# Layer 0's attention stream: probabilities turned by pairs of 64-row transposes

### What does this kernel compute?

```python
# self
scores = jnp.einsum('bhqd,bhkd->bhqk', Q, K) / dk ** 0.5
scores = jnp.where(causal, scores, -jnp.inf)
probs = jax.nn.softmax(scores, axis=-1)
attn = jnp.einsum('bhqk,bhkd->bhqd', probs, V)
...
# cross
qk = jnp.einsum('bhdq,bhdl->bhql', qh, kh) * scale
sm = jax.nn.softmax(qk, axis=-1)
ret = jnp.einsum('bhql,bhdl->bhdq', sm, vh)
```

### What does the change do?

Each 128 x 128 block is turned as two blocks of 64 rows, both with the transpose operation: the upper 64 query rows go to bank 0 of `psT`, the lower 64 to bank 1, and the two are issued one behind the other for all blocks of both heads. The second head was turned before by products with the identity. A bank now holds half the queries of both heads instead of all queries of one head; ScalarE copies bank 0 and VectorE bank 1, each into strips of 64 columns of both heads. TensorE waits for both copies of the slot before ahead of the whole turn, and both banks are signalled at its end.

```diff
+Q2 = P // 2
...
+        def halved(t, a):
+
+            w = plan.width(t)
+            pair = PT[:, (t // 2) % 2, 2 * (t % 2):2 * (t % 2) + 2, 0:w].rearrange("p u (m a c) -> p u m a c", a=2, c=Q2)
+            return pair[:, :, :, a, :], psT[:, a, 0:w].rearrange("p (u m c) -> p u m c", u=2, c=Q2)
...
             def turn(t):
                 pe.wait_ge(s["normed"], t + 1)
-                blocks = (((0, 0, 0), (1, 0, P), (1, 1, 2 * P)) if plan.kind(t) == "self"
-                          else tuple((qt, kt, kt * S + qt * P) for qt in range(2) for kt in range(2)))
+                blocks = ((0, 0), (1, 0), (1, 1)) if plan.kind(t) == "self" else ((0, 0), (1, 0), (0, 1), (1, 1))
+                need(pe, s["copied_a"], t)
+                need(pe, s["copied_v"], t)
                 for u in range(2):
-                    need(pe, s["copied_a" if u == 0 else "copied_v"], t)
-                    for qt, kt, at in blocks:
-                        p = Pr[:, t % 4, 2 * u + qt, kt * P:(kt + 1) * P]
-                        if u == 0:
-                            last = nc.tensor.transpose(psT[:, u, at:at + P], p, c["ident"])
-                        else:
-                            last = nc.tensor.matmul(psT[:, u, at:at + P], p, c["ident"], start=True, stop=True)
-                    last.then_inc(s["turned"], 1)
+                    for m, (qt, kt) in enumerate(blocks):
+                        at = (u * len(blocks) + m) * Q2
+                        for a in range(2):
+                            rows = slice(a * Q2, (a + 1) * Q2)
+                            last = nc.tensor.transpose(psT[:, a, at:at + Q2],
+                                                       Pr[rows, t % 4, 2 * u + qt, kt * P:(kt + 1) * P],
+                                                       c["ident"][rows, rows])
+                            if u == 1 and m == len(blocks) - 1:
+                                last.then_inc(s["turned"], 1)
...
-                w = plan.width(t)
-                nc.vector.tensor_copy(PT[:, i % 2, 2 * (t % 2) + 1, 0:w], psT[:, 1, 0:w]).then_inc(s["copied_v"], 1)
+                nc.vector.tensor_copy(*halved(t, 1)).then_inc(s["copied_v"], 1)
...
-                w = plan.width(t)
-                nc.scalar.activation(PT[:, i % 2, 2 * (t % 2), 0:w], psT[:, 0, 0:w], ACT.Copy).then_inc(s["copied_a"], 1)
+                nc.scalar.activation(*halved(t, 0), ACT.Copy).then_inc(s["copied_a"], 1)
```

More of the change, by code:

```diff
@@ L4 @@
 from contextlib import ExitStack
+import itertools
 F32 = mybir.dt.float32
@@ L438, in layer_0 @@
         block = stack.enter_context(nc.Block())
-        def group_of(t):
-            return t // 2
+        def halved(t, a):
+            w = plan.width(t)
+            pair = PT[:, (t // 2) % 2, 2 * (t % 2):2 * (t % 2) + 2, 0:w].rearrange("p u (m a c) -> p u m a c", a=2, c=Q2)
+            return pair[:, :, :, a, :], psT[:, a, 0:w].rearrange("p (u m c) -> p u m c", u=2, c=Q2)
         @block.tensor
```

### What does the profiler show before the change?

The page is one execution under the profiler, slowest core; times in us unless marked ns, Lnnn a source line. Parts: engine busy times, 40 slices in busy tenths (PEclk is TensorE's granted clock), DMA queues, the critical chain, the costliest instruction groups (busy, mean ns, idle before and its releaser), DMA issues. The chain is left out here.

```text
span 853.1 us, 18300 instructions
## 1 busy us (share of the span) xinstructions
PE 770.9 (90%) x5840; PEld 487.7 (57%) x5840; DVE 612.0 (72%) x2058; ACT 462.9 (54%) x1485; POOL 425.0 (50%) x424
## 2 busy tenths in 40 slices
PE   6999989897969999999999999999796699999944
PEld 3766666665844444555555555788575555555523
DVE  1667787796776777888888888342355678888856
ACT  2477887574431000888888888200233387776734
POOL 4355565562004566656666665100640178888840
PEclk9999999999979999999999999999896599999976
DMA  9500000000003666300000000150268422222225
GB/s 324 190 2 2 2 2 1 2 2 1 1 13 98 168 167 161 99 2 1 2 2 1 2 1 1 70 245 25 77 246 218 140 63 80 73 79 72 74 72 182
DMA packets 32237, 63.17 MB, mean 74 GB/s; under 512 B 6592, under 2 KB 21068, under 8 KB 31280
## 3 DMA queue, kind: packets, MB, share of 16 engines
q1 hardware_dynamic: 20704, 41.40, 15.1%
q0 software_dynamic: 4896, 11.95, 4.5%
q10 hardware_dynamic: 6544, 8.67, 3.8%
HBM read 41.01 MB, written 9.84 MB: 60 GB/s over the span
## 5 line engine op out<-in xcount | busy, mean ns | idle before, releaser
L1428 ACT ACTIVATE a_room<-a_room,a_nm 128x257 f32<-128x257 f32 x256 | 127.2, 499 | 100.7 <-DVE a_nm L1265 99.9
L1470 POOL TENSOR_TENSOR a_room<-a_room,a_rd 128x1024 f32<-128x1024 f32 x64 | 121.2, 1893 | 65.9 <-DVE a_rd L1273 65.5
L1265 DVE CUSTOM_DVE_ANT_0 a_room<-a_ps,table,NSK 128x256 f32<-128x256 f32 x256 | 107.8, 477 | 0.4 <-PE a_ps L1123 0.4
L836 ACT ACTIVATE l_Pr<-l_Sm,l_nm 128x128 f32<-128x128 f32 (+1 forms) x192 | 88.3, 461 | 33.0 <-DVE l_nm L656 18.9
L922 POOL TENSOR_TENSOR l_Pr<-l_Pr,l_rd 128x256 f32<-128x256 f32 (+1 forms) x80 | 81.9, 1041 | 46.8 <-DVE l_rd L670 46.6
L1123 PEld LDWEIGHTS a_ps<-room 64*128 64x128 f32 x512 | 44.1, 186 | 53.2 <-issue 48.5
L1123 PE MATMUL a_ps<-room 64*128 64x256 f32 x512 | 72.3, 402 | 0.5 <-DVE a_nm L1265 0.5
L1245 DVE SCALAR_TENSOR_TENSOR a_room<-a_ps,BQK,table 128x512 f32<-128x512 f32 x80 | 56.4, 746 | 20.5 <-PE a_ps L1204 20.5
L1138 PE MATMUL a_ps<-table,a_room 128*128 128x128 f32 x512 | 69.7, 279 | 1.1 <-ACT a_room L1437 1.1
L1204 PE MATMUL a_ps<-a_room,W 128*128 128x512 f32 x160 | 69.6, 592 | 0.0
L1151 PE MATMUL a_psO<-a_room,room 128*64 128x512 f32 x256 | 68.8, 617 | 0.0
(11 more groups left out here) (333 smaller groups left out, 1790.3 us busy)
## 6 DMA issues: line engine op xcount, KB each, us to landing
room<-a_room SPq DMA_DIRECT2D x96, 64.0 KB, 2.1
room<-a_room ACTq DMA_DIRECT2D x96, 64.0 KB, 2.1
room<-in_w_in SPq DMA_DIRECT2D x1, 6144.0 KB, 18.3
room<-in_c_in SPq DMA_DIRECT2D x1, 4096.0 KB
room<-pairs SPq DMA_DIRECT2D x8, 512.0 KB, 7.8
W<-in_w SPq DMA_DIRECT2D x1, 3072.0 KB, 12.7
room<-in_w_out SPq DMA_DIRECT2D x1, 3072.0 KB, 21.1
W<-in_wo SPq DMA_DIRECT2D x1, 2048.0 KB, 8.3
```

The lines of the kernel that those rows point to most:

```text
L836: nc.scalar.activation(Pr[:, t % 4, n, 0:n_keys], Sm[:, t % 2, n, 0:n_keys], ACT.Exp, bias=nm[:, t % 2, n:n + 1], scale=-1.0, accum_out=de ...
L1265: nc.vector.tensor_tensor_reduce(out=Sm[:, t % 2, n, 0:S], in0=psS(t)[:, n // 2, n % 2, :], in1=c["window"][:, n % 2, :], scale=-1.0, scal ...
L1428: nc.scalar.activation(Pr[:, t % 4, n, :], Sm[:, t % 2, n, :], ACT.Exp, bias=nm[:, t % 2, n:n + 1], scale=-1.0, accum_out=den[:, t % 2, n: ...
L1470: pool.tensor_tensor(p, p, rd[:, t % 2, :].unsqueeze(2).to_broadcast([P, 4, S]), ALU.mult).then_inc(normed, 1)
```

### How long did it take before?

| | |
|---|---|
| median of three runs | 850.3 us (850.22 to 851.81) |
| span of the profiled execution | 853.1 us |
| TensorE matmul busy | 770.9 us, 90% |
| VectorE busy | 612.0 us, 72% |
| ScalarE busy | 462.9 us, 54% |
| GpSimd busy | 425.0 us, 50% |
| turnings on TensorE, 480 passes | first at 50.7 us, last at 199.5 us |

### What happened to the run time?

New time over old: 1.0215, so slower.

The change made the kernel slower: 869.4 us (863.9 to 870.9, four runs) against 850.35 us, a ratio of 1.0215 with the interval 1.0191 to 1.0239. The profiled execution has a span of 867.7 us, before 853.1 us.

The account below looks back on a forecast made before the run. It took VectorE to become the limit soon in cross steps, and ScalarE's work to fill self steps too. Gains of 4.5 us (cross) and 2 us (self) gave 850.3 - 6.5 = about 844 us, range 836 to 852.

Parts of the forecast that it names:

- The turns get shorter: In layer 0's stream, a self turn falls from 1.18 to about 0.8 us, a cross turn from 1.55 to about 1.05.
- The strongest way to the other side: Halves don't overlap; cross turns grow by 0.4 us, self turns by 0.3; kernel about 858 us; slower had chance 0.13.
- The failed step: Pricing the shorter turns in the stream: 6.5 us saved in all, with no term for the clock.
- 4.5 us gained in cross turns: Sixteen cross turns, each 0.5 us shorter, give up to 8 us; 4.5 counted, since VectorE soon becomes the limit.
- 2 us in self turns: Thirty-two self turns, each 0.4 us shorter, give up to 12.8 us; 2 counted, as ScalarE also fills the cycle.

### Why was the prediction wrong?

The prediction was 844 us, range 836 to 852; 869.4 us was measured, slower by 2.15%.

- **The turns get shorter: right, and more than said.** It had read from the weight loads of the score products that a self turn would fall from 1.18 to about 0.8 us and a cross turn from 1.55 to about 1.05 us. At full clock they take 0.59 and 0.71 us: twelve 64-row passes cost less than nine of 128 rows. The Trainium skill, in "TensorEngine Tiling (Array Packing)", section Tiling Modes, says that different tiles of the array can load weights and multiply in parallel. The traces agree: twelve transposes of 64 rows and 64 columns take 0.59 us, while six of 128 rows and 128 columns, as many columns in all, take 0.85 us.
- **The strongest way to the other side: wrong in kind.** It was that the halves wouldn't overlap and the turns grow. They overlap, and at full clock the turn is half as long; the loss isn't a longer turn.
- **The failed step: each saved microsecond of TensorE was counted as a gain or as nothing, at an unchanged clock.** The sum, 4.5 us gained in cross turns and 2 us in self turns, priced every other piece of TensorE's work at its old duration and had no term for the clock. In the kernel after, the granted clock falls from 1.00 to 0.50, 2.4 to 1.2 GHz, at 56 us, after a stretch with 2.94 busy of 4 us, and its mean from 50 to 200 us is 0.65. At half clock the scores take 1.65 us in place of 0.92, the product with V up to 1.08 in place of 0.64, and even the halved turn 0.90 us. The sum of the pieces then sets the step: a self step takes 3.2 us (3.43 and 3.00 by turns) in place of 2.46, and the stream ends 18.0 us later (last turning pass at 217.5 us, before at 199.5 us).
- **That the clock is the main cause is shown by holding it up with other work.** With the pairs kept and one useless product of two passes and 256 columns ahead of each turn, six of ten runs took 849.9 to 853.0 us, at mean clocks of 0.952 to 0.959, where the kernel before took 848.5 to 853.5 us at 0.953 to 0.961; the other four took 859.2 to 863.2 us at 0.939 to 0.945, and in one of them a single fall of about 27 us cost 11.3 us. With two such products the clock stayed at 1.00 throughout the stream, but they were too long, and the kernel took 865.2 us, with self turns 0.43 us further apart than before. The waits and signals of the change alone, on the old passes, gave 851.9 us, ratio 1.0015.
- **Why the clock falls is only in part known.** A lower busy share of TensorE doesn't explain it. With each 64-row transpose made a product of two passes, TensorE had more work than before the change (busy for 38.33 of 40 us from 50 to 90 us, before 37.22), and yet the clock fell in all five runs: they took 892.5 to 948.0 us (in part because the turn then takes 1.55 us) at mean clocks of 0.861 to 0.925. With whole 128-row transposes and no pairs, and TensorE less busy (34.27 of 40 us), it held, or nearly, in eleven runs of twelve, at mean clocks of 0.941 to 0.957. With the one useless product on 64 rows in place of 128, four runs took 866.9 to 884.4 us at 0.905 to 0.924. The pairs of 64 rows are in every variant that fell in all its runs, but with two full-row products beside them the clock held; which property of the work decides stays open. Gaps in TensorE's work seem to have a part: in the profiled runs of all five kernels whose clock fell in the stream, a fall began between 86 and 92 us, right behind the first output projection, where the scores wait for VectorE. But the kernel before has that gap too, and its clock held.
- **The self steps were rightly counted as worth little, the cross steps too highly.** Where the clock is at 1.00, self turns start 2.43 us apart with a turn of 0.85 us and 2.46 us apart with one of 1.18 us. From the sixth to the eighth cross turn the kernel took 6.69 us before and 6.69 us after, both at full clock; VectorE was busy for 6.59 and 6.62 of them and so was the limit already. With 128-row transposes in place of the products, and the clock holding, the kernel took 847.5 us, ratio 0.9959 (0.9941 to 0.9976): 3 us is what that shorter turn is worth. What the pairs would be worth at a clock that holds without a filler no run shows.

The Trainium skill, in "TensorE: Matmul & The Clock Gate", section "What's actually happening", says that the throttled clock, 1.2 GHz, is the default, and that activity releases it to 2.4 GHz. The rows agree in the two levels, 0.50 and 1.00. They don't agree if activity is read as the busy share of the profile: in the kernel after, TensorE was busy for 4.00 of 4 us in each stretch from 60 to 76 us, and the clock stayed at 0.50. Nor does that share tell when it falls: the kernel before had 2.82 busy of 4 us from 84 to 88 us and stayed at 1.00, while with 24 short passes a turn the clock fell to 0.50 at about 92 us, after 4.00 of 4 us and then 3.16 of 4 us. What exactly makes it fall stays open.

### What carries over to other kernels?

Before you shorten TensorE's work in a stage that something else bounds, look at the granted clock of that stage and at what work TensorE keeps: a gain there is spent on waiting, and the clock may go with it, which costs every remaining piece. A high busy share is no assurance that it stays. Read the clock and the busy share together; 4.00 busy of 4 us at 0.50 is a loss, not a full engine. And time such a change in many runs: one with whole 128-row transposes gained 0.4% in eleven and lost 31 us in the twelfth.

### What did the runs show of the hardware?

- Pairs of 64-row transposes overlap well: 12 passes of 64 columns take 0.59 us and 16 take 0.71 us at full clock, against 0.85 us for 6 passes of 128 rows and 128 columns.
- An idle product of 128 x 256 in float32, two passes, holds up what follows it by 0.63 us (62.12 to 62.75 us), and two of them by 1.07 us, so that the second adds 0.44 us, or 0.22 us a pass. That is twice the 0.11 us of a pass of 128 columns, the price at which I had reckoned it.
- The granted clock is not the same in every run of one kernel. One filler product gave 849.9 us at a mean clock of 0.959 and 863.2 us at 0.939 from the same program, and whole-row transposes 845.1 us at 0.957 and 881.9 us at 0.902.
- Once fallen, the clock of the kernel after stayed at 0.50 for some 20 to 27 us each time in the self part, though TensorE was busy nearly all the time, and rose around the output projections (0.50 in 76 to 80 us, 1.00 in 84 to 88 us). It doesn't always rise there: in the profiled run with whole-row transposes it was 0.50 from 86 to 147 us, through the output projection at 107 us.
